# Products of the identity in front of ten waits of TensorE, in a network of twelve small layers

## The chip, the cores and the metric

One Trainium2 chip, 8 cores, each running the same program on its own share of the batch (4 of 32 sequences); the cores exchange nothing. The time is that of the device in microseconds, for the slowest core, as the median of the timed runs.

## The reference

`x` is 32 x 256 x 128, float32. Four pairs of layers follow, each an attention between two feed-forward layers that share their weights, each on a layer norm of `x` and added to `x` (feed-forward layers with a factor 0.5):

```python
x = x + 0.5 * ffn0(ln(x)); x = x + att0(ln(x)); x = x + 0.5 * ffn0(ln(x))
x = x + 0.5 * ffn1(ln(x)); x = x + att1(ln(x)); x = x + 0.5 * ffn1(ln(x))
x = x + 0.5 * ffn2(ln(x)); x = x + att2(ln(x)); x = x + 0.5 * ffn2(ln(x))
x = x + 0.5 * ffn3(ln(x)); x = x + att3(ln(x)); x = x + 0.5 * ffn3(ln(x))
# ffn0: x @ sign(w).T * scale + bias, clipped      att0: 16 heads, relative positions, softmax
# ffn1: the best of 8 experts (128x128) per token  att1: 16 heads over windows of 5 rows of 16, heads mixed
# ffn2: 2 of 16 gated experts and a shared one     att2: one head, softmax
# ffn3: silu(x @ wg.T) * (x @ wu.T) @ wd.T         att3: 16 heads, q and k = elu + 1, num (with rope) / den, no softmax
```

Everything stays float32 (some exact splits into bfloat16 parts apart).

## The kernel before

A core keeps its 4 sequences (8 tiles of 128 tokens) in SBUF through all layers. The layers run as stages one after the other; each stage is a block with a hand-written program for every engine, and between two blocks all engines meet (the block change). The first feed-forward layer is done inside the head of att0, the second half of ffn0 inside the following stage, so the stages are att0 (1), ffn1 (3), att1 (4), ffn1 (5), ffn2 (6), att2 (7), ffn2 (8), ffn3 (9), att3 (10), ffn3 (11). The order of work on an engine is the order in the code; what ties engines together are semaphores (`wait_ge`, `then_inc`). TensorE executes in order, so what stands behind a wait waits too. Attention stages take one sequence at a time (`turn(t, nxt)`, with parts of the next sequence mixed in), feed-forward stages four token tiles (two turns).

Places that the change touches, in TensorE's programs:

- att0's head: the first feed-forward layer (L412 transposes, L457 product), then `tokens(0)` (L384), a wait for `scaled` (six scalings of weights that VectorE makes in `next_weights`, L242 to L248), `project(0)` (L1711), four `repeated_queries` (L1731), `project_values(0)` (L1720), `scores(0, 0)`.
- att0's end: `to_tokens`, `to_features`, `outputs` (L1807) of the last sequence.
- ffn1 (stages 3 and 5): after the last turn. In stage 3 GpSimd then clears two large tiles (`clear`) and prepares weights of later stages; in stage 5 `clear` is empty, and the routing of stage 6 runs beside the last turn (`side`), ending with `turn_weights` (L604).
- att2's end: in the last turn `side.tensor` is called with steps 3 (the router's logits of stage 8, L549) to 7 (`turn_weights`, L604, which waits for VectorE's routing, L556 to L599). Steps 4 to 6 do nothing there.
- att3's head: for the first two sequences `turn_tokens`, `project` (L2219), `swap` (L2224, which waits for the features `feat` made by VectorE or GpSimd), then `denominators(0, 0)` and `(0, 1)` (L2236, den), `project_values(0)` (L2230), and in the first turn `numerators(0, 0)` (L2236). The operands of L2236 are written to DRAM and read back by the DMA queue of SyncE. ScalarE turns a denominator into its inverse by a logarithm and an exponential (L2175, L2179), VectorE multiplies twice (L2000 or L2003), and then takes up the numerators (L2011, L2014).

A pair in stages 6 and 8 is `pair(t, j)`: a product with `pick` (L1101), one with `wg` (L1104), one with `wu` (L1105). L911 is the expert's product in ffn1.

Of the kernel before, what the change touches and what calls it, by code (L numbers as in the profile page):

```python
# [18 lines left out]
P = 128  # L19
# [382 lines left out]
def each_turn(eng, n, turn):  # L402

    for t in range(n):
        turn(t, t + 1 if t + 1 < n else None)


def turn_next(pe, g, ln, ps, signal):

    for k in range(HANDED):  # L410
        pe.wait_ge(ln["next"]["xn_ready"].sem, k + 1)
        last = pe.transpose(ps[:, k * P:(k + 1) * P], ln["next"]["xn"][:, k, :], g["c"]("ident"))  # L412
    last.then_inc(signal.sem, 1)


class Plain:
# [357 lines left out]
def ffn1(nc, g, NB, pre, handed, clear=(), last_late=(), clipped=False):  # L774
# [3 lines left out]
    with ExitStack() as ctx:  # L778
        sb = lambda name, shape, dt=F32: ctx.enter_context(nc.sbuf_tensor(name, shape, dt))
        ln = norm_parts(nc, g, sb, pre, N, handed)  # L780
# [19 lines left out]
        with nc.Block() as block:  # L800
# [88 lines left out]
            @block.tensor  # L889
            def _(pe):  # L890
                def spread(t, e):

                    if e >= SPREAD:
                        pe.wait_ge(own_ready.sem, own_ready.at(t, e - SPREAD + 1))
                    elif t >= 1:
                        pe.wait_ge(own_ready.sem, own_ready.at(t - 1, E))
                    pe.matmul(spread_b[e % SPREAD][:, :], rows[:, e * P:(e + 1) * P], choice[:, t, :], start=True, stop=True).then_inc(spread_ps.sem, 1)

                def turn(t, nxt):
                    if use(t) >= 0:  # L900
                        pe.wait_ge(way.choice_ready.sem, way.choice_ready.at(use(t), 1))
                    for e in range(SPREAD):
                        spread(t, e)
                    for e in range(E):
                        pe.wait_ge(own_ready.sem, own_ready.at(t, e + 1))
                        if e == 0:

                            pe.wait_ge(added.sem, added.at(t, 1))
                        for k in range(N):

                            last = pe.matmul(acc[:, k * P:(k + 1) * P], own[:, e % OWN, k * P:(k + 1) * P], g["wt"][:, WE1 + e, :],  # L911
                                             start=(e == 0 and k == 0), stop=(e == E - 1), skip_group_check=True)
                        last.then_inc(own_used.sem, 1)
                        if e + SPREAD < E:
                            spread(t, e + SPREAD)
                        if nxt is not None and clipped:
                            if e == 1:
                                turn_next(pe, g, before, misc, half.xT_ps)
                            if e == 2:
                                half.product(pe, nxt)  # L920
                            if e == 5:
                                turn_tokens(pe, g, ln, misc, way.xT_ps, nxt)
                            if e == 6:
                                way.gates(pe, use(nxt), nxt)
                            if e == 7:
                                way.turn_choice(pe, use(nxt))
                        elif nxt is not None:
                            if e == 2:
                                turn_tokens(pe, g, ln, misc, way.xT_ps, nxt)
                            if e == 3:  # L930
                                way.gates(pe, use(nxt), nxt)
                            if e == 6:
                                way.turn_choice(pe, use(nxt))
                        elif side is not None:
                            side.tensor(pe, ln, e)

                if not opened:
                    turn_tokens(pe, g, ln, misc, way.xT_ps, 0)
                    way.gates(pe, 0, 0)
                    way.turn_choice(pe, 0)  # L940
                each_turn(pe, turns, turn)


def first_largest(dve, ch, value, best, key, chosen, rank, n, m):
# [280 lines left out]
def att2(nc, g, NB, pre, handed):  # L1225
# [3 lines left out]
    with ExitStack() as ctx:  # L1229
        sb = lambda name, shape, dt=F32: ctx.enter_context(nc.sbuf_tensor(name, shape, dt))  # L1230
        ln = norm_parts(nc, g, sb, pre, N, handed)
# [15 lines left out]
        with nc.Block() as block:  # L1247
# [98 lines left out]
            @block.tensor  # L1346
            def _(pe):
                def project(t):
                    pe.wait_ge(s["xT_ready"].sem, s["xT_ready"].at(t, 1))
                    if t >= 1:  # L1350
                        pe.wait_ge(s["qk_ready"].sem, s["qk_ready"].at(t - 1, 1))
                    for a in range(2):
                        last = pe.matmul(qk_b[:, a * S:(a + 1) * S], g["wt"][:, WQ2 + a, :], xT[:, t % 2, :], start=True, stop=True)
                    last.then_inc(s["qk_ps"].sem, 1)
                    if t >= 1:
                        pe.wait_ge(s["v_ready"].sem, s["v_ready"].at(t - 1, 1))
                    for k in range(N):
                        last = pe.matmul(v_b[:, k * P:(k + 1) * P], xT[:, t % 2, k * P:(k + 1) * P], g["wt"][:, WV2, :], start=True, stop=True)
                    last.then_inc(s["v_ps"].sem, 1)

                def scores(t):
                    pe.wait_ge(s["qk_ready"].sem, s["qk_ready"].at(t, 1))
                    if t >= 2:
                        pe.wait_ge(s["exped"].sem, s["exped"].at(t - 2, 2))
                    for k in range(N):
                        last = pe.matmul(score_b[t % 2][:, k * S:(k + 1) * S], qk[:, t % 2, 0, k * P:(k + 1) * P], qk[:, t % 2, 1, :], start=True, stop=True)
                    last.then_inc(s["score_ps"].sem, 1)

                def turn(t, nxt):
                    if nxt is not None:  # L1370
                        scores(nxt)
                    if t + 2 < NB:
                        pe.wait_ge(s["xT_ready"].sem, s["xT_ready"].at(t + 1, 1))
                        turn_tokens(pe, g, ln, turned, s["xT_ps"], t + 2)
                    if t >= 1:
                        pe.wait_ge(s["probT_ready"].sem, s["probT_ready"].at(t - 1, 1))
                    for k in range(N):
                        pe.wait_ge(s["exped"].sem, s["exped"].at(t, k + 1))
                        for j in range(N):
                            last = pe.transpose(probT_b[:, j * S + k * P:j * S + (k + 1) * P], prob[:, t % 2, k, j * P:(j + 1) * P], g["c"]("ident"))  # L1380
                    last.then_inc(s["probT_ps"].sem, 1)
                    if t + 2 < NB:
                        project(t + 2)
                    if nxt is None and side is not None:
                        for step in range(3):
                            side.tensor(pe, ln, step)
                    pe.wait_ge(s["v_ready"].sem, s["v_ready"].at(t, 1))
                    pe.wait_ge(s["probT_ready"].sem, s["probT_ready"].at(t, 1))
                    if t >= 1:
                        pe.wait_ge(s["added"].sem, s["added"].at(t - 1, 1))  # L1390
                    for k in range(N):
                        for j in range(N):
                            last = pe.matmul(out_b[:, k * P:(k + 1) * P], probT[:, t % 2, j, k * P:(k + 1) * P], v[:, t % 3, j, :], start=(j == 0), stop=(j == N - 1))
                    last.then_inc(s["out_ps"].sem, 1)
                    if nxt is None and side is not None:
                        for step in range(3, 8):
                            side.tensor(pe, ln, step)

                turn_tokens(pe, g, ln, turned, s["xT_ps"], 0)
                project(0)  # L1400
                pe.wait_ge(s["xT_ready"].sem, s["xT_ready"].at(0, 1))
                turn_tokens(pe, g, ln, turned, s["xT_ps"], 1)
                scores(0)
                project(1)
                each_turn(pe, NB, turn)


def att0(nc, g, NB, pre, handed, early, next_late, rest_late, rest_loaded):
# [7 lines left out]
    with ExitStack() as ctx:  # L1416
# [44 lines left out]
        with nc.Block() as block:  # L1461
# [238 lines left out]
            def _(pe):  # L1700
# [150 lines left out]
                first[0].product(pe, 0)  # L1851
                first[1].product(pe, 1)
                tokens(0)
                pe.wait_ge(scaled.sem, 6)
                project(0)
                for w in range(4):
# [10 lines left out]
                to_tokens(NB - 1)  # L1867
                to_features(NB - 1)
                outputs(NB - 1)


def att3(nc, g, NB, pre, handed):
# [8 lines left out]
    with ExitStack() as ctx:  # L1881
# [78 lines left out]
        with nc.Block() as block:  # L1960
# [254 lines left out]
            def _(pe):  # L2215
# [108 lines left out]
                for t in range(2):  # L2324
                    if t >= 1:
                        pe.wait_ge(s["swapped"].sem, s["swapped"].at(t - 1, 1))
                    turn_tokens(pe, g, ln, turned, s["xT_ps"], t)
                    project(t)
                    swap(t)
                denominators(0, 0)  # L2330
                denominators(0, 1)
                project_values(0)
# [389 lines left out]
```

## Time and profile before

| | |
|---|---|
| timed runs | 800.31, 812.77, 820.49 us; median 812.77 |
| the profiled execution | 798.42 us, its slowest core's span 796.4 us |
| spans of the eight cores in it | 784.0 to 796.4 us |
| mean granted TensorE clock | 0.903 (slowest core) to 0.917 |
| busy share of the slowest core | TensorE 84%, VectorE 59%, ScalarE 38%, GpSimd 28% |
| TensorE's instructions | 6792 matmuls, 6792 weight loads |

Times are microseconds from the start of a core's span. A row of the timeline gives start, duration, engine, line, operation, output and inputs, shape and count, and in brackets the engine's idle time ahead of it with what ended it. PE is TensorE, PEld its weight loads, DVE VectorE, ACT ScalarE, POOL GpSimd. The granted clock is a share of 2.4 GHz: 1.00 is that, 0.50 is 1.2 GHz. Matmuls overlap in the pipeline, and a float32 product of 128x128 by 128x128 appears as two instructions.

### The profile page before, as it was taken

To read this page: it belongs to the slowest core of one execution; us is meant where nothing else is said; L and a number is where in the kernel's file an instruction comes from. 1 tells how busy PE (TensorE), PEld (TensorE's weight loads), DVE (VectorE), ACT (ScalarE), POOL (GpSimd) and SP (SyncE) were. 2 spreads that over 40 slices of the span, in tenths; PEclk is the share of its full clock that TensorE was granted. 3 is DMA by queue.
4 is the path that set the end of the run, shared out by engine and by line. 5 is a ranking of instruction groups with operands and counts; after the bars stand their busy time and mean duration, and the time that the engine had idled before them with its cause. 6 is when DMAs were issued, how large, how long until landed. Compare 5 with 4: busy or idle time off the path is not lost. (4 is left out here: it accounts for less than half of the span.)

```text
span 796.4 us, 16618 instructions; the slowest of 8 cores (784.0 to 796.4 us)
## 1 busy us (share of the span) xinstructions
PE 670.7 (84%) x6792; PEld 454.5 (57%) x6792; DVE 466.1 (59%) x1097; ACT 303.5 (38%) x645; POOL 224.8 (28%) x195
## 2 busy tenths in 40 slices
PE   3899999787789898988988898759898459898887
PEld 2676777475477676776764555635465225454444
DVE  6776677545152535353365763446757358987965
ACT  1475666210335353523001322313232348576541
POOL 2313251016110202020001332003241157887550
PEclk9899999968799999998677999869999659899999
DMA  7700000000000000000000000000000143333100
GB/s 181 229 2 2 2 2 3 20 20 1 0 4 2 4 2 3 2 2 2 1 0 1 0 1 0 1 0 1 0 2 1 31 140 93 97 103 114 60 1 27
DMA packets 16235, 23.08 MB, mean 29 GB/s; under 512 B 1776, under 2 KB 12400, under 8 KB 16032
## 3 DMA queue, kind: packets, MB, share of 16 engines
q1 hardware_dynamic: 15104, 21.50, 9.3%
q8 instruction: 54, 0.88, 0.5%
q10 hardware_dynamic: 1056, 0.52, 0.2%
q14 instruction: 21, 0.17, 0.1%
HBM read 18.35 MB, written 3.67 MB: 28 GB/s over the span
## 5 line engine op out<-in xcount | busy, mean ns | idle before, releaser
L2065 POOL TENSOR_TENSOR att_w_fix<-att_miss,att_w 128x512 f32<-128x512 f32 x48 | 65.7, 1382 | 32.0 <-DVE att_w L2011 32.0
L1041 POOL TENSOR_TENSOR ffn_hid<-ffn_hid,ffn_share 128x512 f32<-128x512 f32 x32 | 40.7, 1271 | 113.6 <-DVE ffn_hid L1001 109.3
L1055 ACT ACTIVATE ffn_th<-bank 128x512 f32<-128x512 f32 x36 | 21.6, 599 | 103.7 <-PE bank L1105 103.7
L911 PE MATMUL bank<-wt,ffn_own 128*128 128x128 f32 x256 | 49.8, 362 | 8.1 <-DVE ffn_own L811 8.1
L2236 PE MATMUL bank<-att_q_rows,att_k_rows 72*128 72x256 bf16 x256 | 41.1, 296 | 17.5 <-DVE att_miss L2000 9.0
L1663 ACT ACTIVATE att_prob<-bank,att_low 128x256 f32<-128x256 f32 x128 | 50.2, 476 | 13.9 <-DVE att_low L1512 11.1
L2455 POOL TENSOR_TENSOR att_moved<-att_masked,att_low 128x408 f32<-128x408 f32 x16 | 13.9, 868 | 141.3 <-DVE att_low L2406 141.3
L911 PEld LDWEIGHTS bank<-wt,ffn_own 128*128 128x128 f32 x256 | 44.7, 265 | 15.0 <-DVE ffn_own L811 12.5
L1512 DVE TENSOR_REDUCE att_low<-bank 128x4 f32<-128x1024 f32 x32 | 39.1, 1223 | 23.9 <-PE bank L1754 23.9
L999 DVE SCALAR_TENSOR_TENSOR ffn_hid<-ffn_th,bank 128x512 f32<-128x512 f32 x36 | 24.6, 684 | 44.4 <-ACT ffn_th L1055 44.3
L2272 PE MATMUL bank<-att_w,att_v 128*32 128x256 f32 x256 | 47.4, 409 | 2.1 <-POOL att_w_fix L2065 1.3
L1086 PEld LDWEIGHTS bank<-wd,ffn_hid 128*128 128x128 f32 x288 | 37.2, 192 | 15.9 <-issue 13.4
L2236 PEld LDWEIGHTS bank<-att_q_rows,att_k_rows 72*128 72x128 bf16 x256 | 23.0, 103 | 39.9 <-DVE att_miss L2000 12.4
L2175 ACT ACTIVATE att_inv<-bank 128x512 f32<-128x512 f32 x64 | 34.8, 598 | 18.5 <-PE bank L2236 18.5
L1748 PE MATMUL bank<-att_k,att_q_heads 64*64 64x256 f32 x512 | 40.2, 389 | 1.4 <-DVE att_q_steps L1470 0.8
L2275 PE MATMUL bank<-att_w_fix,att_v 128*32 128x256 f32 x192 | 40.4, 390 | 0.0
L1086 PE MATMUL bank<-wd,ffn_hid 128*128 128x128 f32 x288 | 38.3, 277 | 0.9 <-DVE ffn_hid L1001 0.7
L2589 PE MATMUL bank<-mix,prob_spread 128*102 128x128 f32 x256 | 31.9, 279 | 8.4 <-DVE prob_spread L2426 7.7
L1104 PE MATMUL bank<-ffn_xT,wg 128*128 128x512 f32 x64 | 38.0, 678 | 0.0
L2398 DVE COPY att_v<-bank 102x512 f32<-102x512 f32 x16 | 11.1, 692 | 44.3 <-PE bank L2566 44.3
L2179 ACT ACTIVATE att_inv<-att_inv 128x512 f32<-128x512 f32 x64 | 37.0, 636 | 0.0
L1768 PE MATMUL bank<-const,att_prob 128*128 128x128 f32 x256 | 35.1, 279 | 1.0 <-DVE att_probT L1506 1.0
(362 smaller groups left out, 1467.4 us busy)
## 6 DMA issues: line engine op xcount, KB each, us to landing
att_q_rows<-parts_dram SPq DMA_DIRECT2D x48, 96.0 KB
att_k_rows<-parts_dram SPq DMA_DIRECT2D x48, 96.0 KB
parts_dram<-att_parts SPq DMA_DIRECT2D x8, 384.0 KB, 3.1
wqkv<-in_L_attn_w_qkv_dram SPq DMA_DIRECT2D x1, 1536.0 KB, 11.2
const<-in_const_dram SPq DMA_DIRECT2D x1, 588.0 KB, 4.7
wd<-in_L_ffn_Wd_dram SPq DMA_DIRECT2D x1, 576.0 KB, 7.7
ffn_raw_int<-in_ffn_w_dram SPq DMA_DIRECT2D x1, 576.0 KB, 4.4
x_all<-in_L_attn_x_dram ACTq DMA_DIRECT2D x2, 256.0 KB, 4.5
```

Source lines behind the costliest of these rows:

```text
L911: last = pe.matmul(acc[:, k * P:(k + 1) * P], own[:, e % OWN, k * P:(k + 1) * P], g["wt"][:, WE1 + e, :], start=(e == 0 and k == 0), stop= ...
L1041: pool.tensor_tensor(h, h, share[:, j % 2, :], ALU.mult).then_inc(hid_ready.sem, 1)
L1086: last = pe.matmul(acc[:, k * P:(k + 1) * P], hid[:, j % HID, k * P:(k + 1) * P], g["wd2"][:, j, :], start=(j == 0 and k == 0), stop=(j == ...
L1104: pe.matmul(gb[j % 2][:, :], wg, xT[:, t, :], start=True, stop=True)
L1512: dve.tensor_reduce(low[:, u % 2, :], unit_b[u % 2].rearrange("p half two c -> p (half two) c"), AX.X, ALU.max, negate=True).then_inc(low_ ...
L1663: last = act.activation(prob[:, u % 2, two, half, :], unit_b[u % 2][:, half, two, :], ACT.Exp, bias=low[:, u % 2, 2 * half + two:2 * half ...
L1748: pe.matmul(unit_b[u % 2][cols, half, two, :], q_heads[rows, t % 2, 4 * u + 2 * two + m, :, :].rearrange("p h i -> p (h i)"), k[rows, t % ...
L2065: pool.tensor_tensor(flat(w_fix[:, place % 4]), miss[:, n % 4, :], flat(w[:, n % 6]), ALU.mult).then_inc(w_pool.sem, 1)
L2179: act.activation(inv[:, n % 4, :], inv[:, n % 4, :], ACT.Exp, scale=-1.0).then_inc(inverted.sem, 1)
L2236: last = pe.matmul(banks[e][:, j * S:(j + 1) * S], k_rows[:, kind, 2 * p + e, j * P:(j + 1) * P], q_rows[:, kind, 2 * p + e, :], start=Tru ...
L2272: last = pe.matmul(o_b[32 * grp:32 * grp + 32, 0:S], v[:, t % 2, j, at:at + 32], w[:, (2 * n + e) % 6, j, :], start=(m == 0 and j == 0), s ...
L2275: last = pe.matmul(o_b[32 * grp:32 * grp + 32, 0:S], v[:, t % 2, j, at:at + 32], w_fix[:, by_pool(2 * n + e) % 4, j, :], start=False, stop ...
```

## The change

A helper `keep_warm` multiplies the identity by the identity into a PSUM bank that holds nothing at that time, four products for each unit of `count`; nobody reads the result, and no semaphore is touched. It is called at ten places: 5 units at the end of stage 3 and 1 at the end of stage 5, 6 in att2 between the logits and `turn_weights`, 4 and 1 in att0, and 3, 2, 3, 2 and 4 in the head of att3, 31 units in all. In att2 the empty steps 4 to 6 of `side.tensor` are no longer called.

```diff
+def keep_warm(pe, g, bank, count):
+    for n in range(4 * count):
+        pe.matmul(bank[:, n % 4 * P:(n % 4 + 1) * P], g["c"]("ident"), g["c"]("ident"), start=True, stop=True, skip_group_check=True)
 # ffn1
                 each_turn(pe, turns, turn)
+                keep_warm(pe, g, spread_b[0], 5 if clear else 1)
 # att2, last turn
-                        for step in range(3, 8):
-                            side.tensor(pe, ln, step)
+                        side.tensor(pe, ln, 3)
+                        keep_warm(pe, g, qk_b, 6)
+                        side.tensor(pe, ln, 7)
 # att0
                 tokens(0)
+                keep_warm(pe, g, bank[4], 4)
                 pe.wait_ge(scaled.sem, 6)
                 project(0)
...
                 outputs(NB - 1)
+                keep_warm(pe, g, bank[2], 1)
 # att3
                     turn_tokens(pe, g, ln, turned, s["xT_ps"], t)
                     project(t)
+                    keep_warm(pe, g, num_b[0], 3)
                     swap(t)
+                    keep_warm(pe, g, num_b[0], 2)
+                keep_warm(pe, g, num_b[0], 4)
                 denominators(0, 0)
```

## Rows read from the trace of the kernel before

**Rows 1.** The cores: span, mean granted TensorE clock.

```profile
core 1: 792.2 us, clock 0.912
...
core 3: 796.4 us, clock 0.903
```

**Rows 2.** Stretches, core 3: busy PE, PEld, DVE, ACT, POOL, then PE clock, DMA.

```profile
17.30:24.10 6.80, 4.48 (x11) 3.40 (x12) 4.31 (x10) 1.21 (x3) 2.08 (x3) 0.50 0.89 230
24.10:27.20 3.10, 3.07 (x16) 2.57 (x15) 3.02 (x8) 0.00 (x0) 3.04 (x3) 1.00 1.01 288
35.00:140.00 105.00, 105.00 (x1467) 75.84 (x1466) 74.71 (x142) 68.22 (x160) 28.57 (x27) 1.00 0.01 4
158.79:167.45 8.66, 8.66 (x36) 7.34 (x36) 3.43 (x12) 0.59 (x1) 1.01 (x1) 0.50 0.20 69
...
191.40:194.70 3.30, 3.30 (x32) 3.30 (x32) 0.69 (x1) 0.00 (x0) 3.30 (x2) 1.00 0.00 0
...
621.50:648.20 26.70, 11.55 (x26) 5.78 (x26) 7.68 (x13) 13.55 (x28) 6.12 (x5) 0.50 0.25 77
649.30:659.00 9.70, 6.50 (x27) 2.74 (x26) 9.59 (x20) 2.57 (x5) 7.14 (x6) 0.50 0.46 140
```

**Rows 3.** Timeline, head of att0.

```profile
13.53 0.15 DVE L248 TENSOR_TENSOR col<-col 128x1 f32<-128x1 f32 x1
...
19.06 0.69 PE L384 MATMUL bank<-const,xn 128*128 128x128 f32 x2 [4.67 <-DVE xn L359]
...
20.30 2.04 PE L1711 MATMUL bank<-att_xT,wt 128*128 128x256 f32 x4 [0.55 <-ACT att_xT L1628]
...
22.14 4.58 PE L1731 MATMUL bank<-att_xT,wqx 128*128 128x256 f32 x16
...
26.56 0.61 PE L1720 MATMUL bank<-wt,att_xT 128*128 128x128 f32 x4
```

**Rows 4.** Timeline, the first matmuls of stage 3.

```profile
156.66 2.20 PE L897 MATMUL bank<-choice,rows 16*128 16x512 bf16 x6 [1.73 <-PEq L186]
```

**Rows 5.** Timeline, TensorE's first work in att1.

```profile
201.87 0.66 PE L384 MATMUL bank<-const,xn 128*128 128x128 f32 x2 [6.59 <-PEq L186]
...
203.23 6.72 PE L2546 MATMUL bank<-att_xT,wqkv 128*128 128x256 f32 x16 [0.70 <-ACT att_xT L2472]
```

**Rows 6.** Timeline, start of stage 6.

```profile
426.50 0.37 PE L1101 MATMUL bank<-wT,pick 48*128 48x512 bf16 x1 [2.24 <-PEq L186]
...
428.64 1.84 PE L1105 MATMUL bank<-ffn_xT,wu 128*128 128x512 f32 x2
...
431.69 1.02 PE L1105 MATMUL bank<-ffn_xT,wu 128*128 128x512 f32 x2
```

**Rows 7.** Timeline, end of att2 and start of stage 8.

```profile
531.61 1.11 PE L604 MATMUL bank<-const,parts 128*128 128x128 f32 x4 [6.35 <-DVE parts L599]
...
534.39 0.58 PE L1101 MATMUL bank<-wT,pick 48*128 48x512 bf16 x1 [1.67 <-PEq L186]
...
536.77 1.91 PE L1105 MATMUL bank<-ffn_xT,wu 128*128 128x512 f32 x2
```

**Rows 8.** Timeline, head of att3.

```profile
622.21 2.08 PE L2219 MATMUL bank<-att_xT,wqkv 128*128 128x256 f32 x4 [1.27 <-ACT att_xT L2136]
...
627.33 2.07 PE L2224 MATMUL bank<-att_feat,const 128*128 128x512 f32 x2 [3.05 <-DVE att_feat L1938]
...
639.42 2.08 PE L2224 MATMUL bank<-att_feat,const 128*128 128x512 f32 x2 [3.66 <-POOL att_feat L1938]
...
641.29 1.91 PE L2236 MATMUL bank<-att_q_rows,att_k_rows 72*128 72x256 bf16 x8
...
645.17 0.68 DVE L2000 SCALAR_TENSOR_TENSOR att_miss<-bank,att_inv 128x512 f32<-128x512 f32 x1
...
648.23 1.89 PE L2236 MATMUL bank<-att_q_rows,att_k_rows 72*128 72x256 bf16 x8 [4.18 <-DMA att_k_rows<-parts_dram]
...
649.30 0.69 DVE L2014 TENSOR_TENSOR att_w<-bank,att_inv 128x512 f32<-128x512 f32 x1 [3.46 <-PE bank L2236]
```

## The prediction

> **What bounds the kernel now.** I read the cores first. All eight end within 2% of each other, and the reader is to see that no core works at the full TensorE clock throughout: the slowest, core 3, has a mean granted clock of 0.903 and a span of 796.4 us, core 1 a span of 792.2 [rows 1]. There are two levels, 0.50 (1.2 GHz) and 1.00 (2.4 GHz), so about 2 x (1 - 0.903) = 19%, 154 us, passed at half clock. Then I read the busy time by stretches, to see which stretches are TensorE's own: from 35 to 140 us it is busy for 105.00 of 105.00 us at 1.00, so a delay ahead of that stretch is passed on whole; from 649.3 to 659.0 VectorE is busy for 9.59 of 9.70 us and TensorE, at 0.50, for 6.50, so there a faster TensorE gives nothing, and a late VectorE is passed on [rows 2]. Last I read the timeline at each of the ten places: what TensorE does in front of the wait, what ends the wait, and at which level the work behind it runs. The change can win only where work on the path runs at 0.50 behind a wait.
>
> **The price of a unit.** `keep_warm` multiplies four times, 128x128 by 128x128 in float32; each such product is two matmul instructions (a float32 product of this size always is), so a unit is 8 instructions and the ten places have 31 units, 248 instructions. They wait for nothing, so they run back to back: 32 instructions of this shape began in 3.30 us at 1.00 [rows 2], 0.103 us each. A unit is 0.83 us at full clock and twice that, 1.66, at half. All 31 are 25.7 us at full clock; what counts is what is queued behind them. Two rows tell how soon back-to-back work lifts the clock: from 20.30 on TensorE runs without a gap and 24.1 is the end of 0.50 (3.8 us) [rows 2, 3]; I take 4 us where a chain of units starts cold, and bound it by never.
>
> **A, head of att0, 4 units.** The wait they stand in front of is already over: the last of the six scalings ends at 13.68 (13.53 + 0.15), and TensorE turns the tokens only at 19.06, because VectorE does the scalings first and the norm of those tokens later [rows 3]. Behind the units stand `project(0)`, the repeated queries and the values, which before ran from 20.30 to 27.17 (26.56 + 0.61). The units start behind the transposes, at 19.5. Up to 24.1 that is 4.6 / 1.66 = 2.8 units; the other 1.2 take 1.0 us, to 25.1. The 20 instructions of 256 columns then cost half of their 0.46 us at half clock (four from 20.30 to 22.14): 20 x 0.23 = 4.6, and the values 0.4: 30.1. That is +2.9 us, and the stretch to 140 us passes it on. If the clock rises 0.8 us earlier, because the work begins earlier, it is +2.5; if it stays at half through all four units, 19.5 + 6.6 = 26.1, it is +3.9. I take +2.9.
>
> **B, end of att0, 1 unit.** TensorE begins stage 3 at 156.66, after 1.73 us of block change, so it stopped at 154.93 [rows 4]. The unit ends at 155.7, which may hold up the block change by 0.3. From 158.79 to 167.45 TensorE runs 8.66 us without a gap at 0.50 [rows 2]; were all of it at 1.00, half, 4.3, would go. Bounds: +0.3 to -4.0. No row shows that 0.83 us of work in this thin stretch, with most of the gap left open behind it, holds the clock up; I take -0.5, near the lower end of the gain.
>
> **C, end of stage 3, 5 units.** TensorE waits 6.59 us, to 201.87, for GpSimd's clears and the block change; five units, 4.2 us, lie wholly in that wait and cost nothing as long as it stands (without it 4.2). But from 199.5 to 203.23, where the queries of att1 start, only two transposes are left [rows 5]: 3.7 us nearly idle. Before, the queries ran at 0.42 us an instruction, the pace of half clock (0.46 in A), so the clock had fallen behind 6.59 us of idle time; by what is left open I expect that it falls again, only later. If it didn't come, half of the queries' 6.72 us at most, and rather less because ScalarE and VectorE empty each bank, would go: bounds 0 to -2.5. I take 0.
>
> **D, end of stage 5, 1 unit.** TensorE was idle for 2.24 us, from 424.26 on; the first pair of stage 6 then runs at half clock from 426.50 to 430.48 (428.64 + 1.84), 3.98 us; the next pair ends at 432.71, 2.23 later, at full clock [rows 6]. The unit ends at 425.1 and leaves 1.4 us idle, directly behind the experts' products. If it holds, 3.98 becomes 2.25: -1.7. Bounds: +0.2 (the unit at half clock ends at 425.9, 0.6 ahead of 426.50, and the block change wants some of that) to -1.7. I take -1.7.
>
> **E, att2, 6 units between the logits and the turning of the weights.** The weights are turned at 531.61, in 1.11 us, after 6.35 us of waiting for VectorE, so the logits ended at 525.26; stage 8's first pair runs at half clock from 534.39 to 538.68, 4.29 us [rows 7]. The units start cold at 525.2; with the rise at 529.2, 2.4 are done, and 3.6 x 0.83 = 3.0 more take them to 532.2, 0.6 past the time at which the weights were turned. The turning at full clock gives 0.55 of that back: VectorE's copy is +0.1 late. The first pair at full clock costs 2.2 (as in D): -2.1. Sum -2.0. If the clock never rises the units end at 535.2, and the turning is late by +3.6. Bounds -2.1 to +3.6.
>
> **F, head of att3, 14 units.** TensorE is at 0.50 from 621.5 to 648.2, but busy for only 11.55 of 26.70 us [rows 2]. Three units follow `project(0)` (622.21, four instructions, 2.08 us with the last one's end), so from 624.0; with the rise at 626.2 they end at 627.6, against 627.33 for `swap(0)` [rows 8]. The swap then takes 1.04 instead of 2.07 and ends at 628.7 instead of 629.40. VectorE's next part, the write, and the reading back go with it, so the rows of the numerators land 0.5 to 0.7 earlier than 648.23. Two units behind the swap hide under ScalarE's roundings. `project(1)`, of the same shape, saves 1.0 at full clock, `swap(1)` starts at 638.4 instead of 639.42 with three units before it hidden, and ends at 639.4. Now six units stand in front of `denominators(0, 0)`: 5.0 us, so it starts at 644.4 instead of 641.29. Behind it on TensorE are the second denominators, the values and the numerators. From its start to the end of VectorE's two products on it took 645.85 - 641.29 = 4.56 us; 644.4 + 4.56 = 649.0 is still before 649.30, when VectorE takes up the numerators. So the delay is covered, with 0.3 to spare. I take -0.5. If the six units run at half clock, 10.0 us, the denominators start at 649.4 and the numerators are taken up at 654.0 (+4.7).
>
> **Sum.** 2.9 - 0.5 + 0 - 1.7 - 2.0 - 0.5 = -1.8 us. Against the profiled execution, 798.42, that is 796.6. The three timed runs lie above it by 1.89, 14.35 and 22.07 us; I set the forecast by the lowest of them: 800.31 - 1.8 = 798.5. The median shown is 12.5 above that for reasons that the change doesn't touch.
>
> The 154 us at half clock [rows 1] would allow far more, if TensorE were always the one waited for. The Trainium skill ("TensorE: Matmul & The Clock Gate", section "What's actually happening") says that the ramp costs under 1% of a typical kernel's span; that would be 8 us here, and no gain over it could come from warmth. By it the sum stays and a gain over 2% (16 us) gets no chance; by the rows I leave it a small one.
>
> **Rivals.**
> 1. The full clock is carried on through B and C too: -4.0 and -2.5 in place of -0.5 and 0, so 792.5. For it: these are the long half-clock stretches with dense work behind. Against: 3.7 us nearly idle in C. Chance 0.20.
> 2. Slower: the six units in front of the denominators run at half clock. It decides when `denominators(0, 0)` starts later than 649.30 - 4.56 = 644.7. +4.7 in place of -0.5: 798.5 + 5.2 = 803.7. Against: swap and units keep TensorE dense before. Chance 0.12.
> 3. The change doesn't do what it says: a product of identities doesn't raise the clock. Then A costs 5.8 (26.1 instead of 20.30), B 0.3, D 0.2, E 3.6, F 1.7 for the first swap and about 5 behind it: 16.6, so 817. Against: products of the same shape ran at 1.00 throughout in the row of 191.4 [rows 2]. Chance 0.04.
> 4. Eight cores with more dense work are granted less than 1.00. In the rows 105 us of unbroken work on this core, while the other seven ran the same program, went at 1.00 [rows 2], so nothing speaks for it. At 0.81 that stretch alone would cost 24 us: 822. Chance 0.03. The Trainium skill (same page, section "Seeing it yourself") has a limiter that holds a die at 13/16 once three of its cores run dense matmuls.
>
> The forecast has the rest, 0.61. Each core falls and rises at its own times, so the slowest may be another one: 796.4 or 792.2 is worth 4 us either way.
>
> **Numbers.** 798.5 us. From rival 1, with a few us for another slowest core, to the median run shown less the sum (811): 788 to 812; this leaves out rivals 3 and 4 and some of the rest, 0.15. A change of 2% (16 us) is about what a measurement can tell. Faster by it asks for more than twice rival 1: 0.06. Slower: rivals 3 and 4, 0.07. Within: 0.87.
>
> **What would show it.** A: the values of att0 end near 30.1 instead of 27.17. B: 0.50 or 1.00 behind the block change. C: still 0.50 under att1's queries. D and E: the first pair of stages 6 and 8 in 2.3 us instead of 4. F: `denominators(0, 0)` some 22 us after `project(0)` (19.08 before), numerators no later against it than 26.0. The prediction is wrong if A is hidden, if C stays at 1.00, or if the units themselves take 1.66 us in D, E or behind `swap(1)`.

## The result, and the profile after

| | before | after |
|---|---|---|
| timed runs, us | 796.66, 800.31, 812.77, 820.49 | 816.08, 818.61, 821.90, 822.44 |
| median | 806.54 | 820.25 |
| ratio, 95% interval | | 1.0266 [1.0179, 1.0354] |
| profiled execution | 798.42, slowest span 796.4 | 822.44, slowest span 820.5 |

The changed kernel is slower, where no change was forecast, and 820.25 lies outside the range; whether it is slower by 2% the interval leaves open. The measurement on record names no chip; the experiments below were made on four chips, numbered 7, 4, 10 and 1 as the runs report them, and the result differed between these measurements. One remark is needed for the numbers: any of these kernels, the one before too, has now and then an execution in which both cores of one or two pairs (0 and 1, 2 and 3, and so on) show a mean clock under 0.890 (before: 10 of 39 on chip 7, 3 of 80 on the other three), and a ratio compares the means of the executions that are left without the most disturbed ones, here without 812.77 and 820.49 of the kernel before.

The cores of the changed kernel first; the slowest is core 1:

```profile
core 1: 820.5 us, clock 0.891
...
core 6: 807.2 us, clock 0.911
```

The mean clock has fallen from 0.912 to 0.891 on core 1 [rows 1], although ten places were meant to raise it. The stretches of core 1 say where (busy PE, PEld, DVE, ACT, POOL, then PE clock, DMA):

```profile
24.40:30.00 5.60, 5.60 (x34) 5.08 (x32) 2.69 (x7) 0.84 (x2) 3.02 (x3) 0.99 1.01 329
30.00:35.00 5.00, 4.32 (x67) 3.11 (x65) 2.39 (x7) 0.43 (x2) 1.12 (x2) 0.81 0.68 251
35.00:140.00 105.00, 104.42 (x1194) 73.17 (x1194) 64.27 (x121) 58.21 (x138) 28.34 (x27) 0.81 0.01 2
140.00:178.00 38.00, 35.00 (x426) 24.59 (x426) 22.04 (x49) 17.94 (x42) 1.06 (x2) 0.81 0.01 2
```

The stretch from 35 to 140 us, 1.00 before [rows 2], stands at a third level, 0.81, and holds 1194 matmuls instead of 1467: a ratio of 0.81, so TensorE is as busy and slower. By the windows of the other cores all eight go to 0.81 between 29.2 and 30.2 us and stay there for 140 to 155 us, to near the end of att0. The head of att0 in the timeline of core 1 (L420 is `keep_warm`; L1720 `project`, L1740 the queries, L1729 the values):

```profile
18.96 0.69 PE L384 MATMUL bank<-const,xn 128*128 128x128 f32 x2 [4.30 <-DVE xn L359]
19.44 6.02 PE L420 MATMUL bank<-const 128*128 128x128 f32 x32
25.30 1.03 PE L1720 MATMUL bank<-att_xT,wt 128*128 128x256 f32 x4
26.16 3.62 PE L1740 MATMUL bank<-att_xT,wqx 128*128 128x256 f32 x16
29.62 0.66 PE L1729 MATMUL bank<-wt,att_xT 128*128 128x128 f32 x4
```

`project(0)` takes 1.03 us instead of 2.04 [rows 3], so warming worked; 0.81 comes as the values run. From the timelines of all eight cores I took the time between fixed points of the program and its mean over the cores. The last column is the mean of the changed kernel's profiles from e10, e14 and e17, on chips 4, 10 and 1; `all` ends with TensorE's last product, some 5 us before the span does:

```
between                                   before   after (record)   after (chips 4, 10, 1)
start, first scores of att0                28.15       30.44              30.19
first scores, last output of att0         128.40      148.93             127.84
last output, end of stage 3                40.02       39.70              39.75
end of stage 3, last output of att1       184.57      184.64             184.50
last output of att1, end of stage 5        36.07       36.60              35.50
end of stage 5, end of stage 6             68.75       68.30              68.43
end of stage 6, last output of att2        30.66       30.39              30.22
last output of att2, end of stage 8        76.41       75.23              75.19
stage 9                                    19.28       20.28              20.63
end of stage 9, numerators taken up        30.93       29.60              29.84
numerators taken up, last output of att3  121.79      121.20             120.84
last output of att3, end                   19.36       20.15              19.57
all                                       784.40      805.45             782.50
```

Of the 21.05 us that the record's profile gained, att0 behind its head holds 20.53. On the other three chips att0 behind its head is 0.56 shorter and the whole 1.90. Small differences need care, as even stretches with unchanged code differ from kernel to kernel: att1 takes 184.57 us before and 184.31 in e7, but 186.52 to 187.22 in e3 and its two repeats, and why was not found. The places D, E and F in the record's profile, core 1 (L1109, L1112 and L1113 are the pair of L1101, L1104 and L1105; L1214 and L1215 open stage 9; L2230, L2235 and L2247 are L2219, L2224 and L2236):

```profile
449.71 1.62 PE L420 MATMUL bank<-const 128*128 128x128 f32 x8
452.23 0.37 PE L1109 MATMUL bank<-wT,pick 48*128 48x512 bf16 x1 [0.89 <-PEq L186]
453.49 1.02 PE L1113 MATMUL bank<-ffn_xT,wu 128*128 128x512 f32 x2
...
549.15 7.57 PE L420 MATMUL bank<-const 128*128 128x128 f32 x48
556.56 0.60 PE L611 MATMUL bank<-const,parts 128*128 128x128 f32 x4
558.83 0.37 PE L1109 MATMUL bank<-wT,pick 48*128 48x512 bf16 x1 [1.67 <-PEq L186]
560.10 1.88 PE L1113 MATMUL bank<-ffn_xT,wu 128*128 128x512 f32 x2
...
624.63 1.72 PE L1214 MATMUL bank<-ffn_xT,wt 128*128 128x512 f32 x2 [1.65 <-PEq L186]
626.14 1.91 PE L1215 MATMUL bank<-ffn_xT,wt 128*128 128x512 f32 x2
...
646.97 2.07 PE L2230 MATMUL bank<-att_xT,wqkv 128*128 128x256 f32 x4 [1.17 <-ACT att_xT L2147]
653.16 1.02 PE L2235 MATMUL bank<-att_feat,const 128*128 128x512 f32 x2
...
669.97 1.04 PE L2247 MATMUL bank<-att_q_rows,att_k_rows 72*128 72x256 bf16 x8
672.73 0.61 PE L2247 MATMUL bank<-att_q_rows,att_k_rows 72*128 72x256 bf16 x4 [1.27 <-DMA att_k_rows<-parts_dram]
673.45 0.68 DVE L2025 TENSOR_TENSOR att_w<-bank,att_inv 128x512 f32<-128x512 f32 x1
```

### The profile page after: what moved, and what is told of

Read it like the earlier page. It is cut to its first block and busy times, and to the rows that moved or that the text cites. A ratio compares the mean times of both kernels' runs of the same rounds, so it can differ in the third digit from the quotient of the medians.

```text
span 820.5 us, 17114 instructions; the slowest of 8 cores (807.2 to 820.5 us)
## 1 busy us (share of the span) xinstructions
PE 718.0 (88%) x7040; PEld 500.2 (61%) x7040; DVE 468.1 (57%) x1097; ACT 303.4 (37%) x645; POOL 224.8 (27%) x195
## 5 line engine op out<-in xcount | busy, mean ns | idle before, releaser
L2247 PE MATMUL bank<-att_q_rows,att_k_rows 72*128 72x256 bf16 x256 | 39.1, 285 | 15.3 <-DVE att_miss L2011 9.7
L1757 PE MATMUL bank<-att_k,att_q_heads 64*64 64x256 f32 x512 | 47.0, 446 | 1.3 <-DVE att_q_steps L1479 0.7
L2247 PEld LDWEIGHTS bank<-att_q_rows,att_k_rows 72*128 72x128 bf16 x256 | 22.1, 100 | 35.6 <-DVE att_miss L2011 13.1
L1777 PE MATMUL bank<-const,att_prob 128*128 128x128 f32 x256 | 40.7, 311 | 0.0
L1661 ACT COPY att_probT<-bank 128x512 f32<-128x512 f32 x32 | 18.8, 587 | 54.4 <-PE bank L1777 54.4
L420 PEld LDWEIGHTS bank<-const 128*128 128x128 f32 x248 | 37.2, 239 | 1.3 <-issue 1.0
L420 PE MATMUL bank<-const 128*128 128x128 f32 x248 | 37.2, 321 | 0.0
```

Source lines behind the costliest of these rows:

```text
L420: pe.matmul(bank[:, n % 4 * P:(n % 4 + 1) * P], g["c"]("ident"), g["c"]("ident"), start=True, stop=True, skip_group_check=True)
L1757: pe.matmul(unit_b[u % 2][cols, half, two, :], q_heads[rows, t % 2, 4 * u + 2 * two + m, :, :].rearrange("p h i -> p (h i)"), k[rows, t % ...
L1777: last = pe.transpose(flip_b[two][:, (2 * j + half) * P:(2 * j + half + 1) * P], prob[:, u % 2, two, half, j * P:(j + 1) * P], c("ident"))
L2247: last = pe.matmul(banks[e][:, j * S:(j + 1) * S], k_rows[:, kind, 2 * p + e, j * P:(j + 1) * P], q_rows[:, kind, 2 * p + e, :], start=Tru ...
```

## Experiments

Is it the head, and is it its place, the delay, or the clock? Four kernels on chip 7, where the kernel before took 797.81 (13 runs, with 10 of 52 pairs of cores under 0.890).

**e1**, all units but those of the head (against the changed kernel):

```diff
-                keep_warm(pe, g, bank[4], 4)
```

> The changed kernel without the four units in the head of att0; the other 27 units stay. Theory H (the four units are what puts all eight cores at a granted clock of 0.81 through att0): 1.00 through att0, about 24.6 us + 2.9 us faster than the changed kernel, so 793 to 797 us, 2 to 5 us under the kernel before. Rival R (0.81 comes from the units in general, or from chance): 0.81 again, 815 to 820 us.

793.69 us (10 runs), ratio 0.9956 [0.9911, 1.0001]. No core of its profile shows 0.81, and 2 of 40 pairs of its runs lie under 0.890; core 3, from 35 to 140 us:

```profile
35.00:140.00 105.00, 105.00 (x1468) 75.83 (x1466) 74.73 (x144) 68.34 (x161) 28.05 (x26) 1.00 0.01 2
```

**e2**, the kernel before with the head's four units alone:

```diff
                 tokens(0)
+                keep_warm(pe, g, bank[4], 4)
```

> The kernel before with the four units in the head of att0 alone. Theory H: 0.81 from about 30 us to the end of att0, +25 us for it and +2.9 us for the units: 824 to 829 us. Rival R: no 0.81, only the +2.9 us: 801 to 804 us.

822.22 us (802.69 to 825.54, 4 runs). In the profile cores 0, 1, 6 and 7 go to 0.81 between 28.6 and 29.4 us (spans 812.6 to 819.6), cores 2 to 5 don't (791.0 to 797.8). Core 4, then core 6 from the projection on:

```profile
35.00:140.00 105.00, 105.00 (x1464) 75.71 (x1460) 74.04 (x143) 68.25 (x160) 29.17 (x28) 1.00 0.01 3
```

```profile
24.60:28.40 3.80, 3.80 (x20) 3.39 (x20) 1.63 (x4) 0.84 (x2) 1.96 (x2) 1.00 1.00 325
31.00:33.60 2.60, 2.60 (x48) 1.98 (x44) 0.71 (x1) 0.00 (x0) 0.00 (x0) 0.81 0.91 300
35.00:140.00 105.00, 104.42 (x1194) 73.27 (x1196) 64.44 (x121) 58.20 (x137) 28.40 (x27) 0.81 0.01 3
```

So 0.81 comes in att0 with the units of the head alone, and in e1 not with the others. Pairs of cores (0 and 1, 6 and 7) have it together. By the runs e2 does not settle it: 5 of its 16 pairs lie under 0.890, against 10 of 52 in the kernel before beside it, of whose lower clock no profile shows the place. The one run without such a pair took 802.69.

**e3**, the same four units ahead of `tokens(0)`, in the idle wait:

```diff
+                keep_warm(pe, g, bank[4], 4)
                 tokens(0)
```

> The kernel before with the four units moved ahead of tokens(0), into the wait of 4.67 us there. If the place of the units on the path is what counts: they are hidden, the clock is still 1.00 when project(0) starts, 2 to 3 us gained at the head and no 0.81: 796 us. If dense work of all cores at the start of att0 at full clock is what brings 0.81 (a form of theory H): 0.81 through att0 all the same, about 820 us.

819.61 us (5 runs), ratio 1.0255 [1.0152, 1.0357]. `project(0)` starts at 19.3 to 20.2 us, some 0.5 earlier than before, and warm on seven cores, and the first scores are 1.6 us earlier than before; still six cores go to 0.81 from 24.0 to 24.8 us on. Core 0:

```profile
14.98 3.89 PE L420 MATMUL bank<-const 128*128 128x128 f32 x32
...
19.98 1.10 PE L1718 MATMUL bank<-att_xT,wt 128*128 128x256 f32 x4 [0.55 <-ACT att_xT L1635]
```

```profile
20.00:23.60 3.60, 3.60 (x17) 3.19 (x18) 3.10 (x8) 0.84 (x2) 1.86 (x2) 1.00 0.94 303
25.00:35.00 10.00, 7.85 (x108) 5.70 (x108) 6.46 (x19) 3.77 (x10) 2.27 (x3) 0.81 0.86 277
35.00:140.00 105.00, 105.00 (x1205) 73.20 (x1204) 64.50 (x118) 58.14 (x137) 27.02 (x25) 0.81 0.01 2
```

So not the delay on the path. Over its five runs 18 of 20 pairs had a mean clock under 0.890, far more than the 10 of 52 of the kernel before: this is the run that shows four units in the head to bring it on this chip.

**e4**, the delay without products: TensorE waits for a later clear instead.

```diff
                 tokens(0)
+                pe.wait_ge(s["cleared"].sem, 3)
```

> The kernel before with a wait of the same place and some 3 us (TensorE waits until VectorE has cleared the value tiles, 23.2 us) in place of the four units, without any multiplication. Theory H: no 0.81, only the delay of about 3 us and a start at half clock: 801 to 805 us. Rival D (the shift of att0's start against the loads and the other cores brings 0.81): 0.81 through att0, 825 us.

803.51 us (4 runs); no 0.81 in att0 of its profile, the first scores 2.7 us later than before, and 2 of 16 pairs under 0.890, no more than before. A later att0 doesn't bring it.

What of the head brings it? Again on chip 7; the kernel before took 799.12 (26 runs, this time with 5 of 104 pairs under 0.890).

**e6**, e2 with the queries apart, so that warm TensorE works in pieces:

```diff
+                    if t == 0 and w >= 1:
+                        pe.wait_ge(qx_read.sem, qx_read.at(0, w))
```

> The kernel before with only the four units in front of project(0), as in e2, but now each of the repeated queries of the first sequence waits until the one before it has been read out of its bank. So TensorE still goes through the identity products and comes to project(0) warm, but the projection behind them is no longer one unbroken piece. Theory D (what brings 0.81 is the dense piece of projection, queries and values at full clock that leads straight into att0): the granted clock stays at 1.00 through att0 on most or all cores; the time is the kernel before plus 2.9 us for the units and 0 to 3 us for the pacing, some 800 to 804 where the kernel before takes 797.8. Theory I (the identity products themselves bring it): 0.81 from about 29 to 180 us on four cores or more as in e2, 819 to 826.

813.14 us, ratio 1.0141 [1.0045, 1.0237]. No core of the profile shows 0.81 in att0, but five fall to half clock inside the queries and the first scores come at 33.8 to 36.3 us, 7.3 us late, where I had allowed 2.9 to 5.9. As 4 of the 20 pairs of its runs lie under 0.890, the time mixes this delay with a lower clock, and that the pacing keeps 0.81 away is not shown.

**e7**, no identity product at all, the first sequence's queries made twice:

```diff
-                    for m in range(2):
+                    for m in (0, 1, 0, 1) if t == 0 else (0, 1):
```

> The kernel before with no identity product at all; the two products of each repeated query of the first sequence are made twice (same operands, same bank, signalled after the second time). TensorE is busy from 20.3 to about 31 us without a gap and at full clock from 24.1 on, and goes on into att0. Theory D: the granted clock goes to 0.81 behind it and stays there through att0 on four cores or more, 818 to 826 us. Theory I: 1.00 through att0, and only the 3.7 us of the doubled products are added: 801 to 803.

801.64 us (10 runs), ratio 1.0011 [0.9970, 1.0053]. Core 0 is dense at 1.00 for 6.2 us ahead of the scores and stays at 1.00:

```profile
24.80:31.00 6.20, 6.04 (x30) 5.17 (x29) 3.20 (x8) 0.00 (x0) 2.50 (x3) 1.00 0.98 319
...
35.00:140.00 105.00, 104.09 (x1450) 74.64 (x1450) 74.14 (x142) 68.54 (x162) 28.47 (x27) 1.00 0.01 3
```

Of its pairs 3 of 40 lie under 0.890, about as few as before. That spoke against theory D as I had put it. It is not settled why this stretch, longer than the 3.80 us of e2, brought nothing.

**e8** and **e9**, versions without the head. Behind e1 stage 9 had its first products at half clock on six cores; e8 puts a unit at the end of stage 8, e9 also drops the units at the ends of att0 and stage 3.

```diff
                     down(t, NP - 1)
+                    if nxt is None and pre == "ffn2_8_":
+                        keep_warm(pe, g, cb[0], 1)
```

> e1 (all units but those at the head of att0) and one more unit at the end of stage 8, in the 1.65 us of the block change. In e1 stage 9 took 20.8 us on six of eight cores, 1.5 more than before, because its first six products fell to half clock. If a unit holds the clock across the block change as the one at the end of stage 5 does, stage 9 takes 19.3 on all cores and the time is that of e1 less 1.5: some 792, ratio to before 0.993 to 0.995. If it does not hold, or the block change waits for it, stage 9 stays at 20.8 and the time at e1's 793.7 or 0.3 more.

> e8 without the unit at the end of att0 and the five at the end of stage 3, so with those at the ends of stages 5 and 8, in att2 and in the head of att3 only. If the full clock under stage 3 and under the queries of att1 is worth something (1.0 less 0.4 us in stage 3, and 1.8 at the queries of which att1 keeps 0.3 to 1.2), this is 0.9 to 1.8 us slower than e8. If nothing of it reaches the end, it is 0 to 0.4 faster than e8.

e8: 793.88 us, ratio 0.9929 [0.9889, 0.9969]; e9: 794.83 us, 0.9965 [0.9941, 0.9990]. Stage 9 takes 19.42 in both, 20.44 in e1. Core 0 of e1, then of e8:

```profile
589.54 1.73 PE L1214 MATMUL bank<-ffn_xT,wt 128*128 128x512 f32 x2 [1.65 <-PEq L186]
591.06 1.91 PE L1215 MATMUL bank<-ffn_xT,wt 128*128 128x512 f32 x2
```

```profile
595.35 1.06 PE L420 MATMUL bank<-const 128*128 128x128 f32 x8
597.30 1.10 PE L1216 MATMUL bank<-ffn_xT,wt 128*128 128x512 f32 x2 [0.90 <-PEq L186]
598.23 1.02 PE L1217 MATMUL bank<-ffn_xT,wt 128*128 128x512 f32 x2
```

e8 is faster than the kernel before. The changed kernel was not run on chip 7: its ratio on record is 1.0266, on the other chips, below, 0.9979 to 0.9995. Whether B and C are worth the 0.9 us between e8 and e9 stays open: the intervals overlap.

Do the operands matter? These four ran on chip 4, where the kernel before took 797.07 (30 runs).

**e10**, the changed kernel unaltered, and **e11**, e2 with the query weights as operands, behind the wait for `scaled`:

```diff
+                for n in range(16):
+                    pe.matmul(bank[4][:, n % 4 * P:(n % 4 + 1) * P], g["wt"][:, WQ0, :], g["wt"][:, WQ0, :], start=True, stop=True, skip_group_check=True)
```

> The changed kernel itself, on the chip of this job, beside the three that follow. Theory S (TensorE goes from products of zeros and ones into dense products of real data at full clock, on all cores at nearly the same time, and is granted 0.81 from there on through att0): 0.81 on most cores, 816 to 824 us. If the further units of the change have no part in it, the share of the pairs of cores at 0.81 is about that of e2 (the four units alone; 5 of 16 pairs over its four runs) or of e3 (18 of 20); if they have, it is all of them, as in the profile of the changed kernel (16 of 16).

> e2 with the same 16 products at the head of att0, but of the query weights by themselves (the tile that project(0) uses), not of the identity, and after the wait for scaled. TensorE is as warm as in e2 when project(0) begins, but has had dense data before it, from half clock on. Theory S (a step from products of zeros and ones to dense ones at full clock): few cores at 0.81, and the time is the kernel before plus 2.9 to 3.5, 801 to 804. Theory W (a warm TensorE at the start of project(0) is enough, whatever warmed it): pairs at 0.81 as often as in e2 or more, most runs from 816 to 826.

e10: 795.68 us, ratio 0.9979 [0.9944, 1.0014], no 0.81 in its att0; core 0:

```profile
35.00:140.00 105.00, 104.86 (x1460) 75.65 (x1461) 74.02 (x147) 68.42 (x162) 28.44 (x27) 1.00 0.01 2
```

Both numbers that I had set for it missed, and with them the belief that the record's result belongs to the kernel alone. e11: 801.03, ratio 1.0058 [1.0034, 1.0082]; its time says theory S, its profile says the opposite: all eight cores go to 0.81 between 28.8 and 30.4 us, but cores 0 to 3 come back to 1.00 at 34 and cores 4 to 7 at 44 to 45 us.

**e12**, e2 with two units, and **e13**, e3 with the pacing of e6:

> e2 with two units in place of four at the head of att0: they end at about 22.8 us, before the clock rises (22 to 26 us), so project(0) begins at half clock on most cores and the clock rises inside the projection or the queries, as in the kernel before. Theories S and W both: no more cores at 0.81 than in the kernel before, and +0.5 to +1.5 us, 799 to 802. Theory I (the identity products themselves): pairs at 0.81 at about half of e2's share or more, runs at 816 and above among them.

> e3 (four units ahead of tokens(0), 0.81 on 18 of 20 pairs of cores) with the pacing of e6: each repeated query of the first sequence waits until the one before it has been read. TensorE is warm and project(0) starts on time, but behind it stand short pieces with idle time between them. If the unbroken dense piece is needed (theories S and W), 0.81 is as rare as in the kernel before, and the time is the kernel before plus 3 to 7 us for the pacing, 802 to 806. If it is not, 0.81 on most pairs and 820 to 828.

e12: 801.31, ratio 1.0046 [1.0019, 1.0074], no 0.81 in att0, the first scores 0.5 us late. Most of its 4 us lie elsewhere: in its profile att1, whose code is as before, takes 185.68 us, 1.1 more, and stage 5 some 1.8 more, which is not explained. e13: 803.15, ratio 1.0072 [1.0046, 1.0098], no 0.81 in att0, and half clock inside the paced queries on seven cores. Neither could tell much here, as e10 beside them has no 0.81 in att0 either.

On chip 10 and then on chip 1 (kernel before: 797.12 and 796.80) the changed kernel and e3 were repeated, e11 on chip 10, and **e18**, e3 with the weights as operands, was added on chip 1:

> The changed kernel once more, on the chip of this job. Theory C (some chips grant 0.81 behind dense work at the head of att0, others don't): here the same as early_again, that is, either both have pairs of cores at 0.81 in most runs (816 to 825 us) or neither has (795 to 800, and 803 for early_again). Theory U (the further units keep it away or bring it, whatever the chip): the two differ.

> e3 once more (four units ahead of tokens(0), nothing else of the change). Theory C: as the changed kernel beside it; on a chip that grants 1.00 it costs next to nothing, as the units lie in an idle wait and the projection is earlier warm: 792 to 799. On a chip that doesn't: 818 to 825 as in e3. If it stands at 818 to 825 where the changed kernel doesn't, C falls.

> e11 once more (16 products of the query weights by themselves in front of project(0)). If e15 shows 0.81 here: theory S (a step from products of zeros and ones to dense ones) no more of it than in the kernel before, 801 to 804; theory W (warm is enough) on as many pairs as e2 had or more, 816 to 826. If e15 shows none, this shows none either, 801 to 804, and S and W stay open.

> The changed kernel on the chip of this job. Theory C (it goes with the chip): as e19 beside it, either both at 816 to 825 us with pairs of cores at 0.81 through att0, or this at 0.996 to 1.000 of the kernel before. Theory U (the further units matter): the two differ.

> e3 with 16 products of the query weights by themselves in place of the 16 of the identity, ahead of tokens(0), in the idle wait. Where e19 shows 0.81 on most pairs: theory W (a warm TensorE at project(0) is enough) 0.81 here too, 817 to 825; theory S (the step from products of zeros and ones to dense ones) few pairs or none, and 0.997 to 1.000 of the kernel before. Where e19 shows none: none here, 0.997 to 1.000.

> e3 a third time, beside the two others. Theory C: on chip 7, 0.81 on most pairs and 818 to 825 us; on a chip like 4 or 10 none, and 0.997 to 1.001 of the kernel before.

| | chip | us | ratio | cores at 0.81 at att0's start in the profile |
|---|---|---|---|---|
| e14, changed | 10 | 795.85 | 0.9981 [0.9944, 1.0018] | 2, for 3.8 us |
| e15, as e3 | 10 | 796.11 | 0.9990 [0.9962, 1.0018] | none |
| e16, as e11 | 10 | 803.02 | 1.0055 [1.0021, 1.0089] | 8, for 5 or 15 us |
| e17, changed | 1 | 795.87 | 0.9995 [0.9958, 1.0031] | none |
| e18, weights early | 1 | 798.67 | 1.0008 [0.9965, 1.0051] | 2, for 15 us |
| e19, as e3 | 1 | 797.65 | 1.0008 [0.9963, 1.0054] | none |

The times fit theory C: the same e3 takes 1.0255 of the kernel before on chip 7 and 0.9990 and 1.0008 on chips 10 and 1, and the changed kernel goes with it on these two. That the chip decides, and not the time of the measurement, is not shown: e2 and e3 ran only in the first of its two measurements, and the kernel before alone went from 10 of 52 to 5 of 104 low pairs between these. And e16 and e18 show 0.81 in att0 where I had expected none. Core 0 of e16, and the third of its stretches on core 4:

```profile
25.00:27.60 2.60, 2.60 (x13) 2.29 (x13) 1.19 (x4) 0.84 (x2) 1.52 (x2) 1.00 1.02 332
30.40:33.40 3.00, 3.00 (x55) 2.34 (x51) 0.99 (x1) 0.00 (x0) 0.00 (x0) 0.81 0.63 203
35.00:43.60 8.60, 8.31 (x88) 6.06 (x88) 5.90 (x15) 6.39 (x17) 4.32 (x5) 0.81 0.01 2
46.00:140.00 94.00, 94.00 (x1303) 67.08 (x1305) 65.56 (x120) 59.80 (x140) 22.92 (x21) 1.00 0.01 2
```

```profile
35.00:43.60 8.60, 7.96 (x110) 5.94 (x112) 6.95 (x17) 7.38 (x20) 4.14 (x5) 1.00 0.01 4
```

The lower clock comes here as in the record, at 27.8 to 29.8 us and on all cores, and goes again while TensorE is busy for 94.00 of 94.00 us. So on these chips I estimate its cost at one to three us (19% of 5 to 15); in the record it was about 20.

Last, why the gains stayed small where the head did no harm. Core 4 of e10, stage 6 from its first pair:

```profile
419.11 0.37 PE L1109 MATMUL bank<-wT,pick 48*128 48x512 bf16 x1 [1.35 <-PEq L186]
...
420.37 1.02 PE L1113 MATMUL bank<-ffn_xT,wu 128*128 128x512 f32 x2
...
428.37 0.85 PE L384 MATMUL bank<-const,xn 128*128 128x128 f32 x3 [0.94 <-DVE xn L359]
...
429.47 2.04 PE L1112 MATMUL bank<-ffn_xT,wg 128*128 128x512 f32 x2
431.30 1.85 PE L1113 MATMUL bank<-ffn_xT,wu 128*128 128x512 f32 x2
```

The first pair ends 2.28 us after its start (3.98 before [rows 6]); the fourth, behind two thin waits, is now at half clock on five of eight cores and gives it back. In the profile of before that pair was at 1.00, on core 3:

```profile
438.55 1.12 PE L1104 MATMUL bank<-ffn_xT,wg 128*128 128x512 f32 x2
439.52 1.02 PE L1105 MATMUL bank<-ffn_xT,wu 128*128 128x512 f32 x2
```

There half clock was moved, not removed. Over the whole kernel much of it did go: the mean clock of the eight cores is 0.940 in the profiles of e10, e14 and e17, against 0.912 before, by 2 x (1 - clock) x span an estimated 45 us less at half clock. Only 1.90 us of time came of it, so most of what became warm had not set the time.

## Why the prediction was wrong

**The step that failed** is A's last one, "the stretch to 140 us passes it on", together with the row that dismissed rival 4. I read 105 us at 1.00 in a profile in which the projection had run at half clock, and took the level as a property of the stretch. In the record, and in e3 on chip 7, the same stretch behind a warm lead-in was granted 0.81. The lead-in alone does not decide it: e7, and the changed kernel on chips 4, 10 and 1, went on at 1.00 on all cores but two, and what else it takes stays open. In the record rival 4 came true where I had given it 0.03: at 0.81, 822 forecast for it, 820.25 measured, att0 20.53 us longer against 24 worked out for 105 us (part of att0's time is not TensorE's). The Trainium skill ("TensorE: Matmul & The Clock Gate", section "Seeing it yourself") warns of exactly this level, of a whole die held at it while the load lasts, and of zeroed inputs not showing it. The trace agrees with the level (0.81), and the last point fits chips 4, 10 and 1: in front of `project(0)` identities, mostly zeros, brought it on 2 of 24 cores (e10, e14, e17) and weights on 16 of 16 (e11, e16), ahead of `tokens(0)` on none of 16 (e15, e19) and 2 of 8 (e18). In the record identities brought it on 8 of 8. The rest doesn't agree: 105 us of dense work on eight cores stood at 1.00 before, pairs of cores fell alone in e2, and in e16 it ended under full load.

**The price of a unit** was read a little low: at full clock its instructions start 0.112 us apart, not 0.103 (the count of 32 in the row [rows 2] includes those under way at its ends), so a unit is 0.89 us. The six units in front of the denominators took 5.52 us on every core, with the last one's end, against 5.0.

**The terms,** against the means over the cores of e10, e14 and e17. Stretches that hold no unit moved by about half a us too (att0 behind its head -0.56, stage 5 -0.57, att2 -0.44), so a difference of this size is no effect by itself:

- A, own delay: +2.9 forecast, +2.04 measured (+2.29 on record).
- B: -0.5 forecast, -0.27 measured: the unit holds up the block change by about 0.5 and stage 3 is 0.8 shorter.
- C: 0 forecast, -0.07 measured, but for another reason. I expected half clock again under att1's queries; in e1 it doesn't come back there, which was one of the prediction's signs of being wrong. On its core 0 the queries take 5.9 us up to the keys instead of 7.7, and att1 gives that up later, so rival 1's gain doesn't reach the end.
- D: -1.7 forecast, -0.32 measured. The first pair gains what I said; the loss is in the fourth. The unit itself took 1.62 us on core 1 of the record, as shown above, so near half clock, another of those signs; the pair behind it ran at 1.00 all the same.
- E: -2.0 forecast, -1.22 measured up to stage 8's end: on record the second pair starts 2.2 to 3.2 us after the first (4.22 before), not 2.2 on all cores; on core 1 the first pair's last product is still at half clock, as shown above. Then stage 9, which I hadn't looked at, pays 1.35.
- F: -0.5 forecast, -1.09 measured up to the numerators' being taken up and -0.95 behind. On record the denominators start 23.0 us after `project(0)` (some 22 forecast), the numerators 25.8 (no later than 26.0). Rival 2 didn't come.

The sum, -1.8, stands beside -1.90 in the three profiles where 0.81 was all but absent from att0, and beside 0.4 to 1.7 us less in the times of e10, e14 and e17; as terms erred in both directions and untouched stretches moved by as much, that is luck.

**Rival 3** fell: `project(0)` takes half its time behind the units. **The range** held no place for rival 4, as I gave it 0.03.

## What to carry to other kernels

Filling a wait of TensorE has a second price besides the queue behind it: where the cores go from it into a long dense stretch, the clock granted to that stretch may fall, as it did in the record and on chip 7. Look at the granted clock of the stretch behind each place, on every core and on more than one chip, before counting the gain, and keep the fillers that lead into thin work (e8) apart from those that lead into dense work. Where a filler lifts one half-clock stretch, look for the thin place behind it that takes its turn.

## What the runs showed of the hardware

- A third level, 0.81, that begins within 1 to 2 us on all cores (record, e11, e16), some 4 to 6 us after the warm projection starts, or on a pair alone (6 and 7 in e14 and e18).
- It ended after 3.8 us on a pair (e14), after 5 on one half of the chip and 15 on the other in e11 and e16, and lasted 140 to 155 us, to near the end of att0, in the record, e2 and e3.
- It also comes without products of the identity and far from the head: in e4 and e7 a pair has it from 771 or 772 us on, in the kernel's last stages (core 4 of e4 below). The record has it there too, on cores 2 to 5.
- The same kernel differs by 3% between measurements, mostly by this: 820.25 on record, 795.68, 795.85 and 795.87 on chips 4, 10 and 1, and of the 22.95 us between the profiles att0 behind its head holds 21.09. What makes a chip hold it, and why e7's att0 went without, was not found.

```profile
771.00:788.00 17.00, 13.77 (x65) 9.64 (x63) 7.92 (x12) 2.90 (x5) 0.00 (x0) 0.81 0.05 15
```
